# Local attention of a Perceiver-style program: softmax sums by TensorE with a tile of ones, division after the weighing, work in quarters of four heads

## The diff under test

The exponentials no longer write row sums. PE transposes the undivided exponentials in quarters of four heads, and a quarter is copied to `pT` and weighed on its own: quarters 0 to 2 are copied by VectorE, quarter 3 by ScalarE. Beside the weighing, a matmul with a 128 x 64 tile of ones gives the column sums of `pT`, repeated on the 64 partitions of each head, in banks 5 and 7. VectorE takes the reciprocal of those banks (128 x 512, two in a layer, in place of eight of 128 x 2), and multiplies the weighed values by it where it had copied them to `oT`; the 16 scalings of 128 x 128 are gone. The masks of banks 6 and 7 are placed ahead of the places they had. All extra transposes of the identity between scores and projection are gone; those behind the projection and at the end of the layer stay.

```diff
--- before.py
+++ after.py
@@ -1128,7 +1128,8 @@
         lent = sb("lent", [S, HALF, LD])
         qkT = [sb(f"qkT{i}", [P, LH // 2, S]) for i in range(2)]
         sc, pT = sb("sc", [S, LH, S]), sb("pT", [S, LH, S])
-        mx, total, inv, q_scale = (sb(n, [S, LH]) for n in ("mx", "total", "inv", "q_scale"))
+        mx, q_scale = (sb(n, [S, LH]) for n in ("mx", "q_scale"))
+        inv, ones = [sb(f"inv{i}", [P, 4 * S]) for i in range(2)], sb("ones", [S, LD])
         oT = sb("oT", [P, INNER // P, S])
         spare = sb("spare", [P, 1])
         gate = sb("gate", [P, FT, S])
@@ -1143,8 +1144,8 @@
         rotated, qk_turned, qkT_ready = sem("qk_rotated"), sem("qk_turned"), sem("qkT_ready")
         rot_ready = sem("rot_ready")
         scores_made, max_ready, exp_ready = sem("scores_made"), sem("max_ready"), sem("exp_ready")
-        inverted, scaled, table_in = sem("inverted"), sem("scaled"), sem("table_in")
-        p_turned, pT_ready, pv_made = sem("p_turned"), sem("pT_ready"), sem("pv_made")
+        sums_made, inverted, table_in = sem("sums_made"), sem("inverted"), sem("table_in")
+        p_turned, pT_ready, last_pT_ready, pv_made = sem("p_turned"), sem("pT_ready"), sem("last_pT_ready"), sem("pv_made")
         oT_ready, wo_made, mid_ready = sem("oT_ready"), sem("wo_made"), sem("mid_ready")
         shift_made, h_made, gelu_ready, hT_ready, w2_made = sem("shift_made"), sem("h_made"), sem("gelu_ready"), sem("hT_ready"), sem("w2_made")
         steps, layer_done, cols_ready = sem("steps"), sem("layer_done"), sem("cols_ready")
@@ -1171,6 +1172,10 @@
 
             return [(HALF * half + 4 * par + t, par, 4 * half + t) for t in range(4) for par in range(2)]
 
+        def quarter_heads(q):
+
+            return [(HALF * (q // 2) + 4 * par + t, par, 4 * (q // 2) + t) for par in range(2) for t in (q % 2 * 2, q % 2 * 2 + 1)]
+
         @block.sync
         def _(sp):
             load_biased_ahead(c, sp)
@@ -1182,7 +1187,8 @@
         def _(pool):
             pool.memset(shift[:, :], 0.0).then_inc(mask_step, 1)
             pool.memset(mask[:, :, :], 0.0).then_inc(mask_step, 1)
-            pool.wait_ge(mask_step, 2)
+            pool.memset(ones[:, :], 1.0).then_inc(mask_step, 1)
+            pool.wait_ge(mask_step, 3)
             pool.affine_select(out=shift[:, :], in_=shift[:, :], compare_op=ALU.not_equal, fill=1.0,
                                base=-1, pattern=[[1, S]], channel_multiplier=-1).then_inc(made_mask, 1)
 
@@ -1250,54 +1256,62 @@
                     mm.then_inc(qk_turned, 1)
                 turn(0)
                 place_mask(5)
-                turn(1)
                 pe.wait_ge(v_kept, i + 1)
                 place_mask(6)
+                turn(1)
+                place_mask(7)
                 pe.wait_ge(qkT_ready, 3 * i + 3)
                 for half in range(2):
-                    if half == 1:
-                        place_mask(7)
                     for _, par, t in half_heads(half):
                         lo = par * LD
                         mm = pe.matmul(c.bank(4 + 2 * half + par)[:, (t % 4) * S:(t % 4 + 1) * S],
                                        qkT[0][lo:lo + LD, t, :], qkT[1][lo:lo + LD, t, :], start=False, stop=(t % 4 == 3))
                     mm.then_inc(scores_made, 1)
-                stay_awake(pe, 0, 14)
-
-                def turn_probs(hh):
-                    pe.wait_ge(scaled, LH * i + hh + 1)
-                    return pe.transpose(c.bank(hh // 4)[:, (hh % 4) * S:(hh % 4 + 1) * S], sc[:, hh, :], c.ident[:, :])
-
-                def weigh(half):
-                    for hh, par, t in half_heads(half):
-                        h = 2 * t + par
-                        mm = pe.matmul(c.bank(4 + 2 * half)[par * LD:(par + 1) * LD, (t % 4) * S:(t % 4 + 1) * S],
-                                       v[:, h * LD:(h + 1) * LD], pT[:, hh, :], start=True, stop=True)
-                    mm.then_inc(pv_made, 1)
+
+                def turn_probs(q):
+                    for j, (hh, _, _) in enumerate(quarter_heads(q)):
+                        pe.wait_ge(exp_ready, LH * i + 4 * q + j + 1)
+                        mm = pe.transpose(c.bank(q)[:, j * S:(j + 1) * S], sc[:, hh, :], c.ident[:, :])
+                    mm.then_inc(p_turned, 1)
+
+                def weigh(q):
+                    half = q // 2
+                    if q < 3:
+                        pe.wait_ge(pT_ready, 3 * i + q + 1)
+                    else:
+                        pe.wait_ge(last_pT_ready, i + 1)
+                    if q % 2 == 0:
+                        pe.wait_ge(exp_ready, LH * i + HALF * half + HALF)
+                    for par in range(2):
+                        mm = pe.matmul(c.bank(5 + 2 * half)[par * LD:(par + 1) * LD, q % 2 * 2 * S:(q % 2 * 2 + 2) * S], ones[:, :],
+                                       pT[:, 4 * q + 2 * par:4 * q + 2 * par + 2, :].rearrange("p h s -> p (h s)"), start=True, stop=True)
+                    if q % 2 == 1:
+                        mm.then_inc(sums_made, 1)
+                    for t2 in range(2):
+                        for par in range(2):
+                            _, _, t = quarter_heads(q)[2 * par + t2]
+                            h = 2 * t + par
+                            mm = pe.matmul(c.bank(4 + 2 * half)[par * LD:(par + 1) * LD, (t % 4) * S:(t % 4 + 1) * S],
+                                           v[:, h * LD:(h + 1) * LD], pT[:, 4 * q + 2 * par + t2, :], start=True, stop=True)
+                    if q % 2 == 1:
+                        mm.then_inc(pv_made, 1)
 
                 def project(half):
+                    pe.wait_ge(oT_ready, 2 * i + half + 1)
                     for t in range(4 * half, 4 * half + 4):
                         mm = pe.matmul(c.bank(0)[:, 0:D], oT[:, t, :], wo[:, t, :], start=(t == 0), stop=(t == INNER // P - 1))
                     return mm
 
-                for hh in range(HALF):
-                    stay_awake(pe, 3, 3)
-                    mm = turn_probs(hh)
-                mm.then_inc(p_turned, 1)
-                for hh in range(HALF, HALF + 4):
-                    stay_awake(pe, 3, 3)
-                    turn_probs(hh)
-                for hh in range(HALF + 4, LH):
-                    mm = turn_probs(hh)
-                mm.then_inc(p_turned, 1)
-                pe.wait_ge(pT_ready, 3 * i + 1)
+                turn_probs(0)
+                turn_probs(1)
                 weigh(0)
-                pe.wait_ge(pT_ready, 3 * i + 3)
+                turn_probs(2)
                 weigh(1)
+                turn_probs(3)
+                weigh(2)
+                weigh(3)
                 pe.wait_ge(w_in["wo"], 16 * i + 16)
-                pe.wait_ge(oT_ready, 2 * i + 1)
                 project(0)
-                pe.wait_ge(oT_ready, 2 * i + 2)
                 project(1).then_inc(wo_made, 1)
                 pe.wait_ge(mid_ready, i + 1)
                 pe.matmul(c.bank(1)[:, 0:P], shift[:, :], y[:, P:D], start=True, stop=True).then_inc(shift_made, 1)
@@ -1353,13 +1367,14 @@
                 act.wait_ge(qk_turned, 2 * i + 2)
                 act.copy(qkT[1][:, 0:4, :], c.bank(2).rearrange("p (t s) -> p t s", s=S)).then_inc(qkT_ready, 1)
                 root(0)
-                for hh in range(LH):
-                    if hh % HALF == 0:
-                        act.wait_ge(max_ready, 2 * i + hh // HALF + 1)
-                    act.activation(sc[:, hh, :], score_banks(hh // HALF)[:, hh % HALF, :], ACT.Exp, bias=mx[:, hh:hh + 1], scale=q_scale[:, hh:hh + 1],
-                                   accum_out=total[:, hh:hh + 1]).then_inc(exp_ready, 1)
-                act.wait_ge(p_turned, 2 * i + 2)
-                act.copy(pT[:, HALF:HALF + 4, :], c.bank(2).rearrange("p (t s) -> p t s", s=S)).then_inc(pT_ready, 1)
+                for q in range(4):
+                    if q % 2 == 0:
+                        act.wait_ge(max_ready, 2 * i + q // 2 + 1)
+                    for hh, _, _ in quarter_heads(q):
+                        act.activation(sc[:, hh, :], score_banks(hh // HALF)[:, hh % HALF, :], ACT.Exp,
+                                       bias=mx[:, hh:hh + 1], scale=q_scale[:, hh:hh + 1]).then_inc(exp_ready, 1)
+                act.wait_ge(p_turned, 4 * i + 4)
+                act.copy(pT[:, HALF + 4:LH, :], c.bank(3).rearrange("p (t s) -> p t s", s=S)).then_inc(last_pT_ready, 1)
                 norm.scalar(act, i)
                 act.wait_ge(norm.turned, i + 1)
                 act.activation(c.xT[:, 1, :], c.bank(0)[:, 0:S], ACT.Identity, bias=cols[:, KT + 1:KT + 2], scale=cols[:, 1:2]).then_inc(norm.outT, 1)
@@ -1447,26 +1462,20 @@
                     dve.wait_ge(scores_made, 2 * i + half + 1)
                     chain(dve.tensor_reduce(mx[:, hs], score_banks(half), AX_X, ALU.max, negate=True))
                     dve.tensor_tensor(mx[:, hs], mx[:, hs], q_scale[:, hs], ALU.mult).then_inc(max_ready, 1)
-                def scale(hh):
```

(27 more changed lines are left out.)

## The computation

```python
def local_attention(q, k, v):            # w = WINDOW = 64, nw = n // w
    ...
    bk2, bv2 = (look(bk), look(bv))
    ...
    mask = (it < jb) | (it > jb + w) | (jb == -1)
    sim = jnp.einsum('bhwie,bhwje->bhwij', bq, bk2) * QK_SCALE
    sim = jnp.where(mask, -jnp.finfo(sim.dtype).max, sim)
    attn = jax.nn.softmax(sim, -1)
    out = jnp.einsum('bhwij,bhwje->bhwie', attn, bv2)
    return out.reshape(b, h, n, d)
...
for i in range(DEPTH):
    x = attn_layer(shift_tokens(x), Wqkv[i], q_scale[i], k_scale[i], Wo[i]) + x
    x = ffn_layer(shift_tokens(x), ln_g[i], ln_b[i], W1[i], b1[i], W2[i], b2[i]) + x
```

## Where the time went without the edit

| | |
|---|---|
| runs | 1404.29 us median of 3 (1402.7 to 1418.48) |
| profiled execution | 1405.84 us, span 1404.1 us, mean granted TensorE clock 0.957 |
| busy share of the span | PE 91%, VectorE 66%, ScalarE 61%, GpSimd 8% |
| five layers of the local transformer, 577.3 to 817.2 us | 239.9 us, 48.0 us a layer; PE busy 221.5 us, VectorE 136.9, ScalarE 103.9; granted clock 0.99 |

### Profiler output for the unedited kernel

The page is one execution under the profiler, slowest core; times in us unless marked ns, Lnnn a source line. Parts: engine busy times, 40 slices in busy tenths (PEclk is TensorE's granted clock), DMA queues, the critical chain, the costliest instruction groups (busy, mean ns, idle before and its releaser), DMA issues. The chain is left out here.

```text
span 1404.1 us, 30932 instructions
## 1 busy us (share of the span) xinstructions
PE 1279.8 (91%) x12015; PEld 924.0 (66%) x12015; DVE 923.8 (66%) x1890; ACT 849.7 (61%) x1543; POOL 106.6 (8%) x168
## 2 busy tenths in 40 slices
PE   5999998999999976999898986899999999997588
PEld 5988885555555434656765764577777777775488
DVE  6355545899999514654665464899999999972510
ACT  4555553787888861443543451588888888885232
POOL 3000002000000001110111011000000000000100
PEclk9999998999999987999999997799999999998889
DMA  3998985513150016452344207799999999938140
GB/s 120 296 297 291 299 275 174 70 17 54 25 110 2 2 41 268 198 180 90 119 149 167 102 0 314 262 360 367 351 374 348 366 366 355 377 108 309 80 150 35
DMA packets 84897, 276.25 MB, mean 197 GB/s; under 512 B 10077, under 2 KB 53473, under 8 KB 78465
## 3 DMA queue, kind: packets, MB, share of 16 engines
q1 hardware_dynamic: 84768, 274.48, 56.4%
HBM read 229.36 MB, written 45.09 MB: 195 GB/s over the span
## 5 line engine op out<-in xcount | busy, mean ns | idle before, releaser
L643 ACT ACTIVATE ctx_tiles_then_probT<-banks 128x512 f32<-128x512 f32 (+1 forms) x400 | 213.7, 586 | 60.4 <-PE banks L543 60.0
L2219 ACT ACTIVATE biased_scores<-biased_scores,biased_neg_max 128x896 f32<-128x896 f32 x224 | 234.6, 1048 | 20.6 <-DVE biased_neg_max L2256 20.6
L2250 DVE CUSTOM_DVE_ANT_0 biased_scores<-banks,biased_scores 128x896 f32<-128x896 f32 x224 | 243.4, 1089 | 0.0
L2172 PE MATMUL banks<-ident,biased_scores 128*128 128x128 f32 x1568 | 221.2, 281 | 3.6 <-ACT biased_probT L2226 3.5
L696 DVE TENSOR_REDUCE gqa_chunk_max<-banks 128x1 f32<-128x1024 f32 (+1 forms) x182 | 209.4, 1162 | 22.3 <-PE banks L515 17.8
L2172 PEld LDWEIGHTS banks<-ident,biased_scores 128*128 128x128 f32 x1568 | 169.7, 142 | 57.3 <-issue 57.3
L2226 ACT COPY biased_probT<-banks 128x512 f32<-128x512 f32 x224 | 131.2, 586 | 53.4 <-PE banks L2172 51.2
L2263 DVE COPY biased_probT<-banks 128x384 f32<-128x384 f32 x224 | 124.4, 555 | 32.8 <-PE banks L2172 29.2
L2186 PE MATMUL banks<-biased_probT,biased_wq_then_v 128*32 128x128 f32 x3136 | 119.6, 276 | 0.7 <-DVE biased_probT L2263 0.7
L490 PE MATMUL banks<-ctx_parts_then_keys,kv_parts_then_qb 128*128 128x448 f32 (+1 forms) x504 | 107.2, 370 | 0.0
L2186 PEld LDWEIGHTS banks<-biased_probT,biased_wq_then_v 128*32 128x32 f32 x3136 | 89.5, 109 | 19.6 <-issue 18.6
(11 more groups left out here) (354 smaller groups left out, 1826.7 us busy)
## 6 DMA issues: line engine op xcount, KB each, us to landing
biased_scores<-in_bias SPq DMA_DIRECT2D x112, 896.0 KB, 7.1
keys_scratch<-keys_out SPq DMA_DIRECT2D x140, 224.0 KB, 3.4
biased_keys<-keys_scratch SPq DMA_DIRECT2D x16, 1568.0 KB, 10.3
loc_wqkv<-in_loc_Wqkv SPq DMA_DIRECT2D x6, 3072.0 KB, 10.0
biased_scores<-in_moe_W SPq DMA_DIRECT2D x13, 1024.0 KB, 6.8
ctx_tiles_then_probT<-in_ctxT SPq DMA_DIRECT2D x14, 896.0 KB, 6.3
values_scratch<-_then_weights_then_v_raw SPq DMA_DIRECT2D x7, 1792.0 KB, 7.4
_then_weights_then_v_raw<-values_scratch SPq DMA_DIRECT2D x16, 784.0 KB, 9.8
```

The source lines that it names most:

```text
L643: act.activation(probT[n % PT].rearrange("p b s -> p (b s)")[:, 0:wide], c.bank(4 + n % TURNED)[:, 0:wide], ACT.Exp).then_inc(exped, 1)
L2172: mm = pe.transpose(turn_bank[u][:, (b - b0) * S:(b - b0 + 1) * S], region(e)[:, b * P:(b + 1) * P], c.ident[:, :])
L2219: act.activation(region(e), region(e), ACT.Exp, bias=neg_max[h % 2][:, 0:1]).then_inc(exped, 1)
L2250: dve.tensor_tensor_reduce(part, c.ps[:, first:first + 2, 0:HALF_RUN], part, 1.0, LOWEST, ALU.add, ALU.max, unit_max[h % 2][:, n:n + 1]).t ...
```

## Forecast, written ahead of the run

VectorE was taken as the bound: its two wide reciprocals eat the exponentials' 2.5 us gain, so a layer grows about 1 us, six layers by 6, giving 1411 us, 8 times in 10 between 1396 and 1433.

## On the chip

Slower: a run takes 1.8% more time than it did.

The changed kernel took 1438.42 us (median of 4 runs, 1432.57 to 1439.3); the kernel before took 1410.32 us in its 4 runs of the same sessions (1402.7 to 1418.48). The ratio is 1.0184, 95% interval 1.0136 to 1.0232: slower by 19 to 33 us. Medians are of all runs; ratios and their intervals are of the fast runs alone (those within 1.5% of their kernel's fastest), against the kernel before in the same sessions (1413.7 and 1413.4 us in those of the experiments).

The account below looks back on a forecast made before the run.

Parts of the forecast that it names:

- the reciprocals: Two reciprocals of 128x512 per layer on VectorE, one behind the other before the projection: estimated at 3.4 us each.
- VectorE would then bound the stage: Reciprocals and multiplications end near 642.5, projection at 644.4 in place of 643.5; a layer grows by about 1 us.
- the exponentials: Sixteen per layer on ScalarE, without sums starting about every 0.25 us, not 0.435: end about 2.5 us earlier.
- off the chain: The removed extra transposes on PE were held to be off the chain that sets the projection's end.
- the fall: Granted clock falls as PE idles about 2.4 us before each projection half: 2 to 4 us a layer, 1422 to 1435; three chances in ten.
- The strongest way to a gain: Wide reciprocal at the copy's rate, 0.7 us: PE bounds the projection, ending 3.7 us earlier a layer, 1382 us; no chance stated.

## Afterwards

### Why the prediction was wrong

The prediction said 1411 us (range 1396 to 1433), slower by 6 us through VectorE; the changed kernel took 1438.4 us, and the change cost 1.84% (interval 1.36 to 2.32), 26 us of 1410. The changed stage, six layers of a local transformer, went from 290.1 to 308.6 us.

**Main cause.** Two things make up those 18.5 us, TensorE's lower clock and a longer chain through VectorE. With TensorE's idle time filled by a few extra transposes of the identity, so few that they delay nothing, the changed stage took 296.9 us and the granted clock stayed at 1.00 (2.4 GHz) in layers 2 to 6. So 11.7 us, the larger part, is TensorE at its lower clock (1.2 GHz). The other 6.8 us are 1.5 us in each of layers 2 to 6, the work itself at full clock, less 0.8 in the first layer, where the kernel before was at the lower clock too. The lower clock has two origins in the change. The extra transposes between the scores and the projection were taken out: doing only that to the kernel before cost 9.0 us (299.1). And the wide reciprocals leave TensorE idle for 1.4 and 2.0 us around the first half of the projection, after which the second half, eight matmuls of the same shape, took 2.67 to 3.53 us in four layers in place of 1.97. With the old extra transposes back the second half was still slow in three layers of six. What each origin has of the 11.7 us is not separated. The clock fell once in each layer, at one of the two places; filling only the projection's gap moved it to the exponentials in three of the layers from the second on and saved 5.3 us of the 11.7.

**Right: the reciprocals.** The forecast took a reciprocal of 128x512 from two narrow ones (162 ns for 2 elements, 253 ns for 16) and came to 3.4 us; it took 3.35. That VectorE would then bound the stage was right too: an instruction of the same shape at a copy's rate (690 ns) in its place brought the stage to 281.1 us, and at full clock a layer to 45.5 us from 49.2. Over such an instruction the reciprocals so cost 3.7 us a layer, where the rest of the change, at full clock, wins 2.2 (47.7 to 45.5). The Trainium skill, page "VectorE: DVE Perf Modes", section "First, the fixed hardware budget", says that the reciprocal is an iterative divide that repeats eight times. From that one would estimate that an element costs several times a copy's. The rows agree in direction, (3349 - 162) / 510 = 6.2 ns an element against (690 - 175) / 496 = 1.0 ns for a tensor_scalar (128x512 against 128x16), and no run shows the repeats themselves.

**Mis-sized: the exponentials.** I let them start every 0.25 us without sums, and end 2.5 us sooner. They start every 0.35 us, (5.69 - 0.49) / 15, and the last ends at 25.0 us of a layer in place of 26.5: 1.5 us. The rate came from Gelu activations, which have a bias vector for each partition; the exponentials have a bias and a scale vector. A Gelu of 128x128 takes 0.37 us in the trace, an Identity with both vectors 0.46. The Trainium skill, page "ScalarE: Activation LUTs", section "What ACT_TABLE_LOAD costs", says that each such operand adds about 93 ns. The difference of 0.09 us agrees. That the operand is also what spaces the exponentials is argued from these rows, not tested. The first reciprocal started 0.7 us later than forecast (24.8 us of a layer in place of 24.2), as goes with it, and a layer at full clock was 1.5 us longer than before, where 1 was forecast. That the six came to 6.8 us where 6 were forecast is luck, for it rests on the first layer, 0.8 us shorter than in the kernel before, whose granted clock was 0.60 there from 576 to 580 us of the span; six layers of 1.5 would be 9. The masks placed sooner do their small part: the second maximum starts 1.35 us behind the first in place of 2.07, and the sixteen exponentials follow each other without a wait.

**The step that failed: the clock was kept out of the sum.** The prediction said of the extra transposes that they were off the chain. They delayed nothing, and taking them out still moved the end, because every matmul behind them depends on the clock that they held. It then gave the fall three chances in ten, only before the projection, behind idle times of 2.4 us, at 2 to 4 us a layer, 1422 to 1435 in all. The idle times were 1.4 and 2.0 us, the fall came in every layer, in two of six among the exponentials, and its price was 11.7 / 6 = 2.0 us a layer, at the low end of what was written. With it in the sum the forecast would have been about 1422. The measured ratio on the 1404.3 us of before is 1430, of which the stage explains 1423; the other 7 us lie in parts of the program outside it, which the prediction did not look at. The trace of before could have warned: it shows TensorE busy without a gap, at a granted clock of 1.00, through just the stretch in which the change made gaps, and a granted clock of 0.80 where it was busy 35 of 50 us. The Trainium skill, page "TensorE: Matmul & The Clock Gate", section "HAM oscillation — how this bites in real kernels", tells of a kernel whose matmuls fall back to the lower clock in every tile, because the wait comes back with every tile. This trace agrees, with the layer as the tile: five layers of five from the second on show a window below 1.00, in both traces of the changed kernel. Its next section, "A second HAM failure mode: psum-queue depth-cycling", says that frequent short idle times can do it as well. The kernel before without its extra transposes agrees in part: its clock went to 0.50 with TensorE idle for 0.2 to 0.9 us at a time between transposes, but one idle stretch of 1.96 us stood ahead of them, and no run tells the two apart.

**The other side.** The strongest way to a gain was a reciprocal at a copy's rate, with 1382 us. With one in its place a layer still won 2.2 us at best, not 3.7, and the whole kernel measured 1.0002 (0.9954 to 1.0051) against the kernel before: the stage was 9.0 us shorter, the parts around it 15 us longer in its trace.

**What stays open.** The stage explains 18.5 us of the 26. The part of the program ahead of it took 557.9 to 571.3 us in eight traces, with the same instructions in all, and it was longer where the clock was lower: from 230 to 290 us of the span the granted clock was 0.89 in the four shortest and 0.69 in the longest. That is (0.89 - 0.69) x 60 = 12 us of full-clock time, an estimate from the two clocks, against 13.4 us measured. The kernel before alone varied from 1403.2 to 1426.6 us in 38 later runs. The part behind took 556.1 and 556.6 us in the two traces without the change and 559.0 to 561.3 us in the six with it, at a granted clock of 0.94 and 0.93. What moved the clock in these parts no run isolated, and none of it is shown to come from the change.

### What to carry to other kernels

Filling matmuls are part of a schedule even when nothing waits for them: before they are removed, look for the idle stretches of TensorE that remain (here 1.2, 1.4 and 2.0 us), and put the price of the lower clock on all matmuls behind them, for every pass of a loop. Here 9 us of 290 hung on them in the kernel before, and a filling that was too large (three transposes ahead of each of the first twelve transposes of probabilities) delayed the ready work by 2.5 us a layer, so it has to be smaller than the gap that it fills. Dividing after a matmul turns a column of sums into a full tile: before moving a division there, price the reciprocal by elements per partition (2 x 512 at 6.2 ns, against 8 x 2 before).

### What the runs showed of the hardware that was not expected

- Idle stretches of 1.44 and 2.00 us, with 1.97 us of matmuls between them, were followed by the lower clock in four of six layers of the first trace of the changed kernel; in the other two it had already fallen among the exponentials and was back at 1.00 by then.
- Once the clock has fallen, how long it stays differs from layer to layer: the second layer lost 1.3 us, the third 3.3 us (52.5 in place of 49.2), with the same instructions. Of the 3.3 us, 2.6 were lost behind the residual addition, in the feed-forward part.
- Six layers with such varying parts still took 308.59 and 308.62 us in two executions.
- An exponential of 128x128 without the row sum starts 0.35 us after the one before it, with the sum 0.435 us, though the instruction that reads the sum is recorded with 0.23 us.
